# Layer 1's expert sums joined to x inside layer 2's attention, batch by batch

**Profile.** How to read it: one execution, slowest core, us unless ns; L and a number is a source line. 1 busy time by engine, 2 the same in 40 slices (tenths; PEclk the granted TensorE clock), 3 DMA queues, 4 the chain that set the end, 5 groups by cost and what they waited for, 6 DMA issues and landing times. The chain is left out here.

```text
span 5295.3 us, 85483 instructions
## 1 busy us (share of the span) xinstructions
PE 4043.2 (76%) x24668; PEld 2796.1 (53%) x24669; DVE 2997.5 (57%) x8695; ACT 2066.8 (39%) x4726; POOL 1294.6 (24%) x1681
## 2 busy tenths in 40 slices
PE   5787388854981999999959837778979999967606
PEld 3554255522751666666648725555646666643205
DVE  4666577731333666777743357773136666663685
ACT  2777133411220555555512214443125555532471
POOL 3443111113004033333324424441100000010161
PEclk8999688866995999999979969999989999988858
DMA  5443322222115210000008744341010000010001
GB/s 122 89 91 68 104 51 47 51 102 73 63 60 177 75 48 31 12 10 7 2 24 214 200 126 90 82 86 28 0 32 19 14 16 17 12 54 0 0 0 64
DMA packets 222251, 312.84 MB, mean 59 GB/s; under 512 B 39943, under 2 KB 175455, under 8 KB 213794
## 3 DMA queue, kind: packets, MB, share of 16 engines
q1 hardware_dynamic: 183970, 264.37, 19.1%
q0 software_dynamic: 27648, 36.18, 2.9%
q10 hardware_dynamic: 10368, 9.44, 0.5%
HBM read 190.21 MB, written 138.94 MB: 62 GB/s over the span
## 5 line engine op out<-in xcount | busy, mean ns | idle before, releaser
L1031 POOL DMA_INDIRECT x_slots<-L1fh,L1fslot_of x256 | 252.5, 986 | 78.3 <-issue 78.3
L1319 DVE TENSOR_REDUCE L3nmax<-L3score 128x1 f32<-128x512 f32 x256 | 174.6, 682 | 144.5 <-PE L3score L457 142.8
L1906 PE MATMUL L3fb<-L3fdownT,x 128*128 128x256 f32 x384 | 87.1, 388 | 218.1 <-DVE x L1874 217.8
L1327 ACT ACTIVATE L1prob<-L1score,L1nmax 128x256 f32<-128x256 f32 x512 | 239.1, 477 | 31.8 <-DVE L1nmax L569 18.8
L569 DVE TENSOR_REDUCE L1nmax<-L1score 128x2 f32<-128x512 f32 x256 | 174.8, 683 | 114.2 <-PE L1score L460 93.2
L2540 DVE CUSTOM_DVE_ANT_0 L0masked<-L0score,L0maskrows 128x256 f32<-128x256 f32 x512 | 192.2, 420 | 78.7 <-issue 75.7
L392 ACT COPY L1pT<-L1ptp 128x512 f32<-128x512 f32 x256 | 150.2, 587 | 204.2 <-PE L1ptp L473 195.5
L2545 DVE TENSOR_REDUCE L2nmax<-L2score 128x2 f32<-128x512 f32 x256 | 170.9, 686 | 98.3 <-PE L2score L2733 97.0
L577 PE MATMUL L1work<-L1stream,L1wkv 128*128 128x256 f32 x512 | 125.3, 389 | 128.4 <-DMA L1stream<-in_ctxT 126.0
L392 ACT COPY L3pT<-L3ptp 128x512 f32<-128x512 f32 x256 | 150.2, 587 | 167.5 <-PE L3ptp L473 167.2
L2655 ACT ACTIVATE L0fprobT<-L0ftscore 128x512 f32<-128x512 f32 x256 | 147.5, 602 | 169.2 <-PE L0ftscore L2750 167.7
(11 more groups left out here) (523 smaller groups left out, 11090.5 us busy)
## 6 DMA issues: line engine op xcount, KB each, us to landing
L1fwgu<-in_L1fwgu SPq DMA_DIRECT2D x64, 384.0 KB, 4.1
L0ks<-k_parts SPq DMA_DIRECT2D x96, 128.0 KB
L1fwd<-in_L1fwd SPq DMA_DIRECT2D x64, 192.0 KB, 4.2
L2ks<-k_parts SPq DMA_DIRECT2D x96, 128.0 KB
x_slots<-L1empty SPq DMA_DIRECT2D x8, 1344.0 KB, 14.8
L1fxs<-x_slots SPq DMA_DIRECT2D x64, 168.0 KB, 4.6
m_slots<-L0fnothing SPq DMA_DIRECT2D x9, 1024.0 KB, 11.2
moe0rows<-m_slots SPq DMA_DIRECT2D x72, 128.0 KB, 2.0
```

Source lines behind the costliest of these rows:

```text
L1031: nc.gpsimd.indirect_dma_start(dram["x_slots"], bass.IndirectOffsetOnAxis(slot_of[par][:, t, k:k + 1], 0), rows[par][:, t, :], None, bound ...
L1319: return nc.vector.tensor_reduce(nmax[:, p, 0:1], bank[:, :], AX.X, ALU.max, negate=True)
L1327: ins = nc.scalar.activation(prob[:, t * SEQ:(t + 1) * SEQ], bank[:, t * SEQ:(t + 1) * SEQ], ACT.Exp, bias=nmax[:, p, t:t + 1], accum_out= ...
L1906: mm = nc.tensor.matmul(yp[q % 2][:, 0:D], oq[q % 2][:, k * P:(k + 1) * P], wT["down"][:, k, :], start=(k == 0), stop=(k == FT - 1))
```

**Old kernel.**

- time, median of 3: 5300.53 us (5288.02 to 5303.69)
- the profiled execution's own time: 5297.21 us
- its span: 5295.3 us
- mean granted TensorE clock: 0.883
- busy: TensorE, vector engine, ScalarE, GpSimd: 76%, 57%, 39%, 24%

**Computes.**

```python
x = x + tanh(g_ffn[1]) * _L1_ffn_ref(layernorm(x), ...)     # 64 experts, the best 8 of each token, and a shared one
x = x + tanh(g_xattn[2]) * _L2_xattn_ref(layernorm(x), ctx, ctx, Wq, bq, Wk, bk, Wv, bv, Wo, bo)

def _L2_xattn_ref(query, key, value, ...):                  # 16 heads of 16
    q, k, v = proj(query, Wq, bq), proj(key, Wk, bk), proj(value, Wv, bv)
    q, k = q * cos + rotate_half(q) * sin, k * cos + rotate_half(k) * sin
    attn_w = softmax(einsum('bhqd,bhkd->bhqk', q, k) * Hd ** -0.5)
    return einsum('bhqk,bhkd->bhqd', attn_w, v) @ Wo.T + bo
```

**Change tried.** The block that loaded and added the sums is gone. Layer 2's attention gets three buffers for the sums; its SyncE list loads both tensors' rows of batch n right after the context of batch n, and its vector engine adds them to each other and to x in front of batch n's statistics. Five semaphores are new, and all are cleared at each clearing.

```diff
-            rows = [sb(f"rows{i}", [P, 2, QT * D], ctx=inner) for i in range(AHEAD)]
-            with nc.Block() as block:
-                @block.sync
-                def _(sp):
-                    for c in range(BATCH):
-                        wait(sp, S["added"], c - AHEAD + 1)
-                        for i in range(2):
-                            sp.dma_start(rows[c % AHEAD][:, i, :]..., dram[f"y_sums{i}"][c * SEQ:(c + 1) * SEQ, :]...
-                                         ).then_inc(S["stream"][c % AHEAD], 16)
-                @block.vector
-                def _(dve):
-                    def join(c):
-                        dve.wait_ge(S["stream"][c % AHEAD], 32 * (c // AHEAD + 1))
-                        nc.vector.tensor_tensor(two[:, 0, :], two[:, 0, :], two[:, 1, :], ALU.add
-                                                ).then_inc(S["copied"], 1)
-                    def add(c):
-                        dve.wait_ge(S["copied"], c + 1)
-                        nc.vector.tensor_tensor(xs, xs, rows[c % AHEAD][:, 0, :], ALU.add).then_inc(S["added"], 1)
...
-            zero_semaphores(nc, S["all"])
...
                         sp.dma_start(dst, src).then_inc(S["stream"][buf], 16)
+                    if fns.get("load_sums"):
+                        fns["load_sums"](sp, n, buf)
...
-                def norm(n):
+                def norm(n, rnd, buf):
+                    if fns.get("norm_first"):
+                        fns["norm_first"](dve, n, rnd, buf)
                     if fns.get("norm_wait"):
                         fns["norm_wait"](dve, n)
...
                             if h == 14:
-                                norm(c + 3)
+                                norm(*batch(i, k + 3))
...
+        sums = [sb(f"sums{i}", [P, 2, QT * D]) for i in range(3)]
+
+        def load_sums(sp, n, buf):
+            wait(sp, S["joined"], n - 2)
+            for i in range(2):
+                sp.dma_start(sums[buf][:, i, :].rearrange("p (t d) -> p t d", t=QT),
+                             dram[f"y_sums{i}"][bass.ds(n * SEQ, SEQ), :].rearrange("(t p) d -> p t d", p=P)
+                             ).then_inc(S["sums_in"][buf], 16)
+
+        def norm_first(dve, n, rnd, buf):
+            dve.wait_ge(S["sums_in"][buf], 32 * (rnd + 1))
+            nc.vector.tensor_tensor(sums[buf][:, 0, :], sums[buf][:, 0, :], sums[buf][:, 1, :], ALU.add
+                                    ).then_inc(S["joining"], 1)
+            dve.wait_ge(S["joining"], n + 1)
+            rows = keep["x"][:, bass.ds(n * QT, QT), :].rearrange("p t d -> p (t d)")
+            nc.vector.tensor_tensor(rows, rows, sums[buf][:, 0, :], ALU.add).then_inc(S["joined"], 1)
+            dve.wait_ge(S["joined"], n + 1)
+            nc.vector.memset(keep["scratch"][:, 0:1], 0.0)
```

More of the change, by code:

```diff
@@ L2240, in routed_experts @@
             zero_semaphores(nc, S["all"])
-        with ExitStack() as inner:
-            rows = [sb(f"rows{i}", [P, 2, QT * D], ctx=inner) for i in range(AHEAD)]
-            with nc.Block() as block:
-                @block.sync
-                def _(sp):
-                    for c in range(BATCH):
-                        wait(sp, S["added"], c - AHEAD + 1)
-                        for i in range(2):
-                            sp.dma_start(rows[c % AHEAD][:, i, :].rearrange("p (t d) -> p t d", t=QT),
-                                         dram[f"y_sums{i}"][c * SEQ:(c + 1) * SEQ, :].rearrange("(t p) d -> p t d", p=P)
-                                         ).then_inc(S["stream"][c % AHEAD], 16)
-                @block.vector
-                def _(dve):
-                    def join(c):
-                        dve.wait_ge(S["stream"][c % AHEAD], 32 * (c // AHEAD + 1))
-                        two = rows[c % AHEAD]
-                        nc.vector.tensor_tensor(two[:, 0, :], two[:, 0, :], two[:, 1, :], ALU.add
-                                                ).then_inc(S["copied"], 1)
-                    def add(c):
-                        dve.wait_ge(S["copied"], c + 1)
-                        xs = flat(keep["x"][:, c * QT:(c + 1) * QT, :])
-                        nc.vector.tensor_tensor(xs, xs, rows[c % AHEAD][:, 0, :], ALU.add).then_inc(S["added"], 1)
[L2269 to L2273, removed]
-            zero_semaphores(nc, S["all"])
 def stacked_attention(nc, keep, S, dram, cfg):
@@ L2627, in _ @@
                 for n in range(2):
-                    norm(n)
+                    norm(*batch(0, n))
                     normed(n)
@@ L2635, in _ @@
                         split_matrix(r, dve, nc.vector.tensor_tensor, "q", n)
-                norm(2)
+                norm(*batch(0, 2))
                 normed(2)
@@ L2941, in make @@
         return dict(weights=weights, h=h, bias=bo, gate=4, pro_fill=pro_fill, pro_copy=pro_copy, epi_fill=epi_fill, epi_copy=epi_copy,
-                    pro_more=pro_more, pro_engine=lambda j: "dve" if j == 3 else "act", epi_engine=lambda j: "act" if j == 0 else "dve",
+                    load_sums=load_sums, norm_first=norm_first, pro_more=pro_more, pro_engine=lambda j: "dve" if j == 3 else "act", epi_engine=lambda j: "act" if j == 0 else "dve",
                     stream=lambda n, buf: (cT[buf][:, :, :],
@@ L3248, in flamingo @@
                  "route_vareps", "route_rstd", "route_normed", "route_filled", "route_copied", "route_tick",
-                 "shared_rows", "shared_added", "shared_link"]
+                 "shared_rows", "shared_added", "shared_link", "joining", "joined"]
         S = {n: ctx.enter_context(nc.semaphore(n)) for n in names}
@@ L3252, in flamingo @@
         S["stored"] = [ctx.enter_context(nc.semaphore(f"stored{i}")) for i in range(2)]
-        for n in ("stacked", "tops_in"):
+        for n in ("stacked", "tops_in", "sums_in"):
             S[n] = [ctx.enter_context(nc.semaphore(f"{n}{i}")) for i in range(3)]
@@ L3257, in flamingo @@
             S[n] = [ctx.enter_context(nc.semaphore(f"{n}{i}")) for i in range(4)]
-        S["all"] = [S[n] for n in names] + S["stacked"] + S["tops_in"] + S["stream"] + S["stored"]
+        S["all"] = [S[n] for n in names] + S["stacked"] + S["tops_in"] + S["sums_in"] + S["stream"] + S["stored"]
         x_loaded = ctx.enter_context(nc.semaphore("x_loaded"))
```

**Outcome.** Change in run time: -0.4%.

| | before | after |
|---|---|---|
| time, median | 5297.35 us (6 runs) | 5271.16 us (6 runs) |
| profiled execution: time, span | 5297.21, 5295.3 us | 5274.61, 5272.8 us |
| mean granted TensorE clock | 0.883 | 0.888 |

The ratio is 0.996 with a 95% interval of 0.9949 to 0.997: 26 us fewer by the medians, 16 to 27 us by the interval. A second comparison on another chip gave 0.9951 (0.9938 to 0.9964).

What follows compares the result with a forecast made beforehand. The removed part was taken as bound by the vector engine, fed by DMAs, with TensorE and ScalarE idle. Block, head, thirteen batches and clears: -41.2 + 5 + 16 + 2 = -18, so 5282 us, range 5265 to 5298.

Steps and rivals of the forecast that it cites:

- The block that goes: Part alone between two barriers before layer 2's first load, TensorE and ScalarE idle: 41.2 us go, barrier and semaphore clears included.
- The head: Batch 0 of layer 2's attention: its statistics wait for two loads and two additions, about 4 us, taken as 5 with queueing.
- The steady stage: Thirteen batches, additions between row maxima of heads 14 and 15: about 1.5 us more vector work, 1.2 us charged each, 16 in all.
- The feedback through the q stacks: Each batch's delay feeds back through the q chain, its store and load: 3 us lost in each of thirteen batches, 39 us.
- The clears: Five more semaphores cleared at each of about twelve barriers: under 4 us, taken as 2.
- the forecast's case of a slower kernel: Layer 2's q chain feedback, 39 us, with 7 for head and clears, makes 5305 us; chance of slower 0.08.

**Why it came out at 26 us, where 18 were forecast.**

**The main cause.** A stretch of 41 us in which TensorE and ScalarE did nothing is gone: from the experts' last scatter to layer 2's first weight load it was 55.3 us and is 14.4. Inside layer 2's attention the same loads and additions cost about 5 us in all: from its first weight load to the next stage's first statistics it took 548.7, 550.6, 553.8 and 548.5 us in four traces without the additions (the kernel before, the same with five more clears, the changed kernel without loads and additions, and with the loads alone; mean 550.4) and 553.3, 556.7 and 556.2 us in three with them (the changed kernel twice, and once on semaphores that were there before; mean 555.4). About 2.4 us of the 5 lie ahead of the first score (41.3 us after the weight load became 43.6), the other 3 in the sixteen batches (479.6 to 482.6 us), and that last difference is smaller than the spread of single traces (477.5 to 481.6 us without the additions).

**The block that goes.** The forecast read it as the distance between two alike points, 3041.67 to 3082.89 us, barrier and clearing included, 41.2 us. The traces show 40.8. Right.

**The head.** Five us were forecast for the loads that batch 0 must wait for and its additions. The statistics did move by 5.1 us against the weight load (8.8 to 14.0). The first score moved by only 2.4 us on the mean of the traces (3.4 in the one with these figures): k's projection and its copy, which the chain also needs, run while the sums are on their way. What was priced was the delay of one instruction, not of the chain behind it.

**The steady stage: the term that was mis-sized.** The forecast charged 1.2 us for each of thirteen batches, 16 us, because TensorE waits for row maxima at that place and for q stacks behind the norm. It measured about 3 us in all, and thirteen batches of equal work (the third batch's first score to the sixteenth's) took 399.3, 402.4, 400.2 and 398.3 us without the additions and 400.6, 401.6 and 404.4 with them, 2.2 us more by the means.

The additions stand between the row maxima of heads 14 and 15, so the one of head 15 comes later. That delay was priced, but this row maximum was not yet what TensorE waited for. In one batch of the changed kernel the two additions run from 3215.30 to 3216.71; TensorE waits for a q stack until 3217.31 and then makes k's projection until 3219.5. The row maximum of head 15, 1.5 us later than without the additions, is done at 3218.36, and the next score, at 3219.58, waits for nothing. In none of the thirteen batches of the three traces with two additions does a wait of TensorE end with this row maximum. It ends 3.0 to 3.1 us after the output of the batch before was added to x, the last work of the vector engine ahead of this place (1.5 us without the additions). With four more additions it ends 5.4 to 5.5 us after, and in ten of thirteen batches TensorE waits for it. In six of the ten a q stack came late as well, and the wait for the row maximum began at 4.2 to 4.5 us; in four no stack was late, and it began at 2.1 to 2.5. So the slack depends on the late stack, which was there in every batch with two additions; beside it, 1.1 to 1.4 us more might have fitted in, as an estimate from these figures. The kernel with four more took 5314.39 us, 20.6 us more than before.

What is left over is a balance. In the thirteen batches TensorE's idle time rose from 84.8 to 92.5 us by the means and its busy time, for the same matmuls, fell from 315.3 to 309.8; its mean granted clock there was 0.91 to 0.93 without the additions and 0.93 to 0.95 with them. Without the lower busy time the additions would have cost 8 us, still half of what was forecast. But the traces touch (busy 311.4 us in one without and 313.0 in one with them), and why the clock moved is not shown. The vector engine's own waits for scores are no measure of the slack: they fell from 79.6 to 56.0 us with the two additions, 24 us for 16 us more of busy time, and were 71.4 us with four more, when the price had set in. There the thirteen batches took 39 us more than with two additions: 18 us of it idle TensorE, 21 us busy TensorE at a clock of 0.88. So the price of 1.2 us a batch was wrong for the first 1.4 us of work, and one like it would have been too low for the next 2.8, which cost 3.0.

**The feedback through the q stacks** (each batch's delay passing on through the making, storing and loading of q), the strongest way to a slower kernel, showed at most at a fraction of its price. In the thirteen batches TensorE waited 22.6, 19.6, 27.2 and 18.6 us for q stacks without the additions and 29.0, 32.4 and 32.5 with them, about 9 us more, where the forecast's case of a slower kernel had 3 us for each batch, 39 in all. A batch became hardly longer by it: 30.8 to 31.1 us with the additions, 30.6 to 31.0 without. Whether the stacks came later or TensorE, at the higher clock, reached them earlier was not taken apart. With four more additions the wait was 24.6 us, so the 3 us a batch lost there do not lie in this wait; those for row maxima rose from 39.7 to 51.8 us, and TensorE was busy longer at the lower clock.

**The clears.** Two us were forecast, half of an upper bound of four that came from twelve clearings and a gap of 6.9 us for a hundred clears. Five more semaphores lengthened the list of clears from 6.4 to 7.0 us behind layer 2's attention and from 6.7 to 7.6 us at the first one; added to the kernel before, they made sixteen lists 7.6 us longer by the trace and the kernel 3.5 us longer by the means (ratio 1.0007, 0.9998 to 1.0016). Kept out of the changed kernel, they gave 6.5 us back by the means. This term was too small: there are sixteen lists and not twelve, the added clears took 7.6 / 80 = 95 ns each where the mean of the list is 67, and halving the bound had no reason in the traces.

**The sum.** -40.8 at the block, +5 in the stage, +6.5 for thirteen clearings elsewhere at 0.5 us each make -29; 26 and 28 us were measured in two comparisons. The forecast of 18 erred by 13 us too much in the steady stage, 2.5 too much at the head and about 5 too little for the clears, so it came as near as it did because two errors were partly undone by the third.

**What stays open.** Without additions the kernel was 11 us faster than the changed one by the means of twelve executions each (5257.5 and 5268.9), while the stage accounts for 5. The part ahead of the change ended anywhere from 3018.3 to 3033.9 us in eight traces of the same arithmetic, 15 us apart, and not in order of the kernels; the part behind the stage took 1663.0 to 1671.2 us. It is enough to hide 6 us, but that it does so was not shown. The changed kernel's slack was probed with one size of extra work alone, and no run held the clock fixed.

By the Trainium skill, "SBUF — State Buffer", section "Who interferes with whom", a vector instruction with two SBUF inputs contends with a GpSimd instruction that reads SBUF. The trace agrees, as the next section but one shows; the additions are not 0.69 us everywhere, and the slow ones are those that ran beside GpSimd.

**What to carry to other kernels.**

The part that stood by itself between two barriers cost its whole length here, so moving such work into a neighbouring stage can pay even where the receiving engine seems to be waited for. Before charging the work in full, look at what the waiting engine does in the same few microseconds: here it waited for a DMA and had other matmuls, and 1.4 us of additions fitted in. Test such slack with some extra instructions: two additions a batch cost 0.2 us, four more cost 3. Count what a change adds at every barrier of the kernel, far from the place of the change. And where single executions differ by 15 us, compare stages between traces and not only totals.

**What the runs showed of the hardware.**

Two additions of the same size and type take 0.69 us when GpSimd is idle, and 1.38 and 1.52 us where GpSimd is splitting q into parts, as in batch 1 of the changed kernel:

```profile
3075.50 1.27 POOL L2298 TENSOR_TENSOR L2qpart<-L2qwhole,L2zeros 128x512 bf16<-128x512 f32 x1 [2.05 <-DVE L2qwhole L2917]
...
3075.94 1.38 DVE L2865 TENSOR_TENSOR L2sums<-L2sums 128x512 f32<-128x512 f32 x1
...
3076.85 1.48 POOL L2301 TENSOR_TENSOR L2qleft<-L2qwhole,L2qpart 128x512 f32<-128x512 f32 x1
3077.35 1.52 DVE L2869 TENSOR_TENSOR x<-x,L2sums 128x512 f32<-128x512 f32 x1
```

Both engines work from two SBUF tiles here. GpSimd was slowed too: its second and third instruction of this split took 1.48 and 1.59 us, against 1.15 and 1.26 in the kernel before, so the four ended 5.73 us after the start of the first and not 5.07. The wait of the normalisation for GpSimd hid the additions, but not these 0.66 us.

The mean granted clock of TensorE over the thirteen batches was 0.91 to 0.93 without additions, 0.93 to 0.95 with two and 0.88 with six (four, three and one trace). TensorE's idle time rose each time, from 85 to 92 and to 110 us, so more idle time did not go with a lower clock alone. Why is not shown.

Clears of single semaphores by GpSimd cost time by their number: sixteen lists of 100 took 106.9 us and of 105 took 114.5, and fifteen of 100 and 105 took 99.7 and 107.8.
